# Layer norm factors in PSUM, all norms of tiles 1 to 3 on VectorE, and a reordered first tile

## The edit

The first and the second norm's factors of a tile are copied into a few columns of the read projection's PSUM slot, and VectorE makes zn and xn of tiles 1 to 3 with an operation that takes the factor from there, broadcast along the row; GpSimd makes no norms of these tiles. The read projection into that slot now waits until xn is done. Besides, the first tile is reordered. The products of beta with the projection weights are summed on VectorE from a broadcast copy of beta, not by TensorE. Wb and Wc are loaded ahead of W1 and turned on TensorE earlier. The first gates are summed and passed through the sigmoid in half tiles, and W2's magnitudes are summed later. In tile 0 the sigmoid behind the logarithm is made as half of one plus a tanh, between the first gelus, with one more VectorE operation per half of the channels; the initial state is doubled and the result halved to fit.

```diff
             sp.wait_ge(piece_loaded[PIECES - 2], 16)
-            sp.dma_start(w1_rows.rearrange("p (f d) -> p f d", d=D),
-                         W1.rearrange("(f p) d -> p f d", p=P)).then_inc(w1_loaded, 16)
             for i, w in ((1, Wb), (2, Wc)):
                 sp.dma_start(w_proj[:, i * KB:(i + 1) * KB, :],
                              w.rearrange("(k p) d -> p k d", p=P)).then_inc(proj_loaded[i], 16)
+            sp.dma_start(w1_rows.rearrange("p (f d) -> p f d", d=D),
+                         W1.rearrange("(f p) d -> p f d", p=P)).then_inc(w1_loaded, 16)
             for k in range(KB):
                 sp.dma_start(w2_rows[:, k * FF:(k + 1) * FF], W2[k * P:(k + 1) * P, :]).then_inc(w2_loaded[k], 16)
...
-            def second_norm(t):
...
-                for s in range(SUBS):
-                    nc.gpsimd.tensor_scalar(zn[:, s, :], tile_rows(t, s, 1), minus_mean[:, t, s:s + 1],
-                                            rsqrts[:, t, 1, s:s + 1], ALU.add, ALU.mult).then_inc(zn_done, 1)
...
+            act.dma_start(beta_rows[:], beta.rearrange("(a d) -> a d", a=1).broadcast_to([P, D])
+                          ).then_inc(beta_loaded, 16)
...
+            def first_gates():
...
+                for h in range(2):
+                    for e in range(KB):
+                        act.wait_ge(first_gate_summed, KB * h + e + 1)
+                        mm = nc.scalar.activation(gate[0][:, e, h * HALF:(h + 1) * HALF], first_gate(h, e), ACT.Sigmoid,
+                                                  bias=bias_gate[:, e:e + 1], scale=1.0 / PROJ_SCALE)
+                        mm.then_inc(gate_done if h == 1 else first_gate_done, 1)
...
+            def balance(e):
+                act.wait_ge(log_done, e + 1)
+                nc.scalar.activation(keep[:, e, :], keep[:, e, :], ACT.Tanh, scale=0.5).then_inc(keep_done, 1)
...
-            act.wait_ge(bias_ready, 1)
-            gates(0)
+                                     scale=(0.5 if t == 0 else 1.0) / (PROJ_SCALE * PROJ_SCALE)).then_inc(mixed_done, 1)
+            first_gates()
             high_first(0, x_turned, x_turn_slot[0], x_hi, x_hi_first)
-            log(0, 0)
+            for k in range(KB):
+                half = slice(k * FF, (k + 1) * FF)
+                magnitude_sums(1 + k, w2_rows[:, half], magnitudes[:, half], w2_loaded[k])
             high_first(1, x_turned, x_turn_slot[1], x_hi, x_hi_first)
-            log(0, 1)
-            keeps(0)
+            for e in range(KB):
+                log(0, e)
...
-                    if f >= 1:
+                    if t == 0 and f < KB:
+                        balance(f)
+                    elif t == 0 and f < G_BUFFERS:
+                        g_high(t, f - KB)
+                        if f == G_BUFFERS - 1:
+                            g_high(t, f - 1)
+                    elif f >= 1:
                         g_high(t, f - 1)
-                    if t + 1 < TILES and f == (3 if t == 0 else 1):
+                    if t + 1 < TILES and f == (4 if t == 0 else 1):
                         high_z(t + 1)
...
-            def sum_beta(dst, j0, j1):
-                pe.wait_ge(beta_weighted, KB if j0 == 0 else 2 * KB)
-                for j in range(j0, j1):
-                    for k in range(KB):
-                        mm = nc.tensor.matmul(dst[:, j - j0:j - j0 + 1], w_beta[:, k, j * P:(j + 1) * P], ones[:],
-                                              start=(k == 0), stop=(k == KB - 1))
-                mm.then_inc(beta_summed, 1)
...
+                for e, low_z in ((0, False), (1, False), (0, True), (1, True)):
+                    if low_z:
+                        pe.wait_ge(z_lo_first, h + 1)
+                    elif h == 1 and e == 1:
...
+                        pe.wait_ge(mean_floored, 1)
...
+                            mm = nc.tensor.matmul(first_gate(h, e), w[:, k, e * P:(e + 1) * P], z[:, half_subs(h), k, :],
...
-            pe.wait_ge(pool_consts, 4)
-            keep_warm(16)
-            turn_weights(slot[0], 0, 1)
+            pe.wait_ge(pool_consts, 2)
+            keep_warm(14)
+            pe.wait_ge(par_loaded, 16 * 6)
+            nc.tensor.transpose(slot[1][:, 0:NPAR], par_rows[:], ident[0:NPAR, 0:NPAR]).then_inc(par_turned, 1)
             keep_warm(8)
-            pe.wait_ge(par_loaded, 16 * 7)
-            nc.tensor.transpose(slot[1][:, 0:NPAR], par_rows[:], ident[0:NPAR, 0:NPAR]).then_inc(par_turned, 1)
-            pe.wait_ge(rsqrts_done, 1)
-            keep_warm(12)
-            for h in range(2):
-                pe.wait_ge(zn_done, HSUBS * (h + 1))
-                turn_half(h, zn, slot[2 + h], z_turned)
-                if h == 0:
-                    sum_beta(slot[1][:, HALF + KB:HALF + 2 * KB], 0, KB)
+            turn_weights(turned_first, 0, 1)
+            keep_warm(4)
+            pe.wait_ge(zn_done, HSUBS)
+            turn_half(0, zn, slot[2], z_turned)
+            pe.wait_ge(gamma_ready, 1)
+            turn_weights(turned_rest, 1, 3)
+            pe.wait_ge(zn_done, SUBS)
+            turn_half(1, zn, slot[3], z_turned)
             pe.wait_ge(proj_lo, KB)
             pe.wait_ge(par_ready, 1)
             pe.wait_ge(z_hi_first, 1)
             project_gates_half(0)
-            pe.wait_ge(bias_ready, 1)
-            average_magnitude(0, 1, slot[1][:, HALF:HALF + 1])
-            turn_weights(slot[2], 1, 3)
+            average_magnitude(0, 1, slot[2][:, HALF:HALF + 1])
             pe.wait_ge(z_hi_first, 2)
-            pe.wait_ge(mean_floored, 1)
             project_gates_half(1)
             pe.wait_ge(xn_done, HSUBS)
-            pe.wait_ge(z_lo_first, 2)
             turn_half(0, xn, x_turn_slot[0], x_turned)
-            pe.wait_ge(gate_done, 1)
+            pe.wait_ge(xn_done, SUBS)
+            pe.wait_ge(first_gate_done, KB)
+            pe.wait_ge(proj_lo, 2 * KB)
+            turn_half(1, xn, x_turn_slot[1], x_turned)
+            pe.wait_ge(gate_done, KB)
+            project(0, in_slot, KB).then_inc(in_summed, 1)
             average_magnitude(1, 1 + KB, slot[0][:, HALF:HALF + 1])
-            pe.wait_ge(proj_lo, 2 * KB)
-            pe.wait_ge(beta_weighted, 2 * KB)
-            project(0, in_slot, KB).then_inc(in_summed, 1)
-            pe.wait_ge(gate_done, 2)
-            pe.wait_ge(xn_done, SUBS)
-            turn_half(1, xn, x_turn_slot[1], x_turned)
-            pe.wait_ge(mean_floored, 2)
-            sum_beta(slot[0][:, HALF + KB:HALF + NPROJ], KB, NPROJ)
             pe.wait_ge(x_lo_first, 1)
             project(0, read_slot, 2 * KB).then_inc(read_summed, 1)
...
-                        pe.wait_ge(w1_turned, 32)
-                        pe.wait_ge(x_lo_first, 2)
+                        pe.wait_ge(w1_turned[0], 16)
+                        pe.wait_ge(x_hi_first, 2)
                         if f == 0:
 
                             pe.wait_ge(decay_done, KB)
-                            pe.wait_ge(bias_ready, 2)
+                            pe.wait_ge(mean_floored, 2)
+                        else:
+                            pe.wait_ge(x_lo_first, 2)
...
+                    pe.wait_ge(w1_turned[1], 16)
...
+                passes = [(k, n) for k in range(KB) for n in range(2)]
...
+                    passes = [(k, n) for n in range(2) for k in range(KB)]
+                for k, n in passes:
+                    if t == 0 and f == 0 and (k, n) == (0, 1):
+                        pe.wait_ge(x_lo_first, 2)
...
+                if e == (1 if t == 0 else 0) and t + 1 < TILES:
+                    pe.wait_ge(xn_done, SUBS * (t + 2))
                 project(t, read_slot, 2 * KB + e).then_inc(read_summed, 1)
...
-                    if f == (4 if t == 0 else 5):
+                    if f == 5:
                         project_in(t, 1)
-                    if f == 5:
+                    if f == (6 if t == 0 else 5):
                         project_read(t, 1)
...
-            def first_norm(t):
+            def norms(t):
...
+                dve.wait_ge(gate_done, KB * t)
...
+                    dve.wait_ge(read_done, 1)
+                nc.vector.tensor_copy(read_slot[:, 0:2 * SUBS], rsqrts[:, t, :, :].rearrange("p n s -> p (n s)")
+                                      ).then_inc(rsqrts_placed, 1)
+                dve.wait_ge(rsqrts_placed, t)
+                dve.wait_ge(moments_done, 4 * t + 8)
+                if t == 1:
+                    dve.wait_ge(z_turned, 2)
...
+                    dve.wait_ge(z_hi_made, t - 1)
+                    dve.wait_ge(z_lo_made, t - 1)
...
-                for s in range(SUBS):
-                    norm(xn, 0, t, s, xn_done)
+                for dst, at, done in ((zn, SUBS, zn_done), (xn, 0, xn_done)):
+                    for s in range(SUBS):
+                        nc.vector.scalar_tensor_tensor(dst[:, s, :], tile_rows(t, s, 1), minus_mean[:, t, s:s + 1],
+                                                       read_slot[:, at + s:at + s + 1].broadcast_to([P, D]),
```

(147 more changed lines are left out.)

38 lines of the change are left out of this document (12 added, 26 removed).

## The program it belongs to

```python
xn = layernorm(x)                     # x: 4 tiles of 1024 rows x 256
Z  = layernorm(xn) * gamma + beta
A  = sigmoid(Z @ Wa.T + ba);  P = cumprod(A, axis=1)
Bx = Z @ Wb.T + bb;           S = cumsum(Bx / (P + 1e-8), axis=1)
attn = (Z @ Wc.T + bc) * (P * (h0 + S)) + xn
ffn  = gelu(xn @ ternary(W1).T + b1) @ ternary(W2).T + b2
out  = x + attn + ffn                 # ternary(W) rounds W / mean|W| to -1, 0, 1
```

## The kernel as it stood

| what | us |
|---|---|
| median of 3 runs (204.3 to 204.39) | 204.31 |
| the profiled execution | 205.98 |
| span of its profile | 203.9 |
| TensorE matmul busy | 196.8 |
| ScalarE busy | 139.8 |
| GpSimd busy | 137.3 |
| VectorE busy | 134.4 |

### Profiler output for the unedited kernel

The page is one execution under the profiler, slowest core; times in us unless marked ns, Lnnn a source line. Parts: engine busy times, 40 slices in busy tenths (PEclk is TensorE's granted clock), DMA queues, the critical chain, the costliest instruction groups (busy, mean ns, idle before and its releaser), DMA issues.

```text
span 203.9 us, 3151 instructions
## 1 busy us (share of the span) xinstructions
PE 196.8 (97%) x1232; PEld 123.4 (61%) x1232; DVE 134.4 (66%) x184; ACT 139.8 (69%) x133; POOL 137.3 (67%) x131
## 2 busy tenths in 40 slices
PE   5699999999999999999999999999999999999994
PEld 4485664445858844444689744444689744446994
DVE  3886999999999587779996446867172225281023
ACT  2149999996967979956947579948978057729100
POOL 1647998999999899793989815674980035655600
PEclk9999999999999999999999999999999999999999
DMA  6996279550555414051631315053801300000014
GB/s 178 275 334 196 51 188 211 171 101 2 113 99 103 154 51 93 13 103 26 117 66 51 103 56 103 0 103 59 150 0 51 130 28 0 0 0 3 0 60 146
DMA packets 39961, 18.81 MB, mean 92 GB/s; under 512 B 29686, under 2 KB 39692, under 8 KB 39948
## 3 DMA queue, kind: packets, MB, share of 16 engines
q1 hardware_dynamic: 39904, 18.62, 36.7%
q10 hardware_dynamic: 44, 0.01, 0.0%
HBM read 7.09 MB, written 4.19 MB: 55 GB/s over the span
## 4 chain that ended last, share of the span: by engine, by line
PE 73%; POOL 8%; ACT 6%; DVE 6%; DMA 2%; issue 2%; SPq 1%; ACTq 0%; POOLq 0%
PE slot L663 25%; PE slot L563 23%; PE slot L649 19%; POOL g_lo L373 4%; PE slot L656 3%; ACT g_hi L478 2%; DMA gelu<-in_L_attn_Wa_dram 2%; DVE keep L838 2%; POOL zn L330 2%; ACT g_lo L426 2%; PE slot L584 2%; POOL rsqrts L317 1%; DVE bn L734 1%; ACT gelu L498 1%; SPq L235 1%
## 5 line engine op out<-in xcount | busy, mean ns | idle before, releaser
L373 POOL TENSOR_TENSOR g_lo<-gelu,g_hi 128x1024 f16<-128x1024 f32 x32 | 73.3, 2314 | 40.9 <-ACT g_hi L478 40.8
L498 ACT ACTIVATE gelu<-slot,par 128x1024 f32<-128x1024 f32 x32 | 35.6, 1113 | 29.6 <-PE slot L649 29.5
L649 PE MATMUL slot<-x_hi,w1T 128*128 128x512 f16 x128 | 38.1, 379 | 0.0
L649 PE MATMUL slot<-x_lo,w1T 128*128 128x512 f16 x128 | 38.1, 379 | 0.0
L663 PE MATMUL slot<-w2T,g_lo 128*128 128x256 f16 x256 | 33.2, 273 | 0.0
L478 ACT CAST g_hi<-gelu 128x1024 f16<-128x1024 f32 x32 | 32.8, 1040 | 0.0
L663 PE MATMUL slot<-w2T,g_hi 128*128 128x256 f16 x256 | 28.9, 273 | 0.5 <-ACT g_hi L478 0.5
L877 DVE TENSOR_TENSOR rows<-slot,rows 128x512 f32<-128x512 f32 x15 | 10.3, 690 | 28.5 <-PE slot L656 27.0
L663 PEld LDWEIGHTS slot<-w2T,g_hi 128*128 128x128 f16 x256 | 24.9, 98 | 4.7 <-ACT g_hi L478 1.1
L663 PEld LDWEIGHTS slot<-w2T,g_lo 128*128 128x128 f16 x256 | 25.0, 98 | 2.8
L563 PE MATMUL slot<-z_hi,w_hi 128*128 128x512 f16 x88 | 22.6, 379 | 0.1
(11 more groups left out here) (91 smaller groups left out, 255.9 us busy)
## 6 DMA issues: line engine op xcount, KB each, us to landing
out_dram<-rows SPq DMA_DIRECT2D x15, 256.0 KB, 2.1
rows<-in_L_attn_X_dram SPq DMA_DIRECT2D x3, 1024.0 KB, 6.4
rows<-in_L_attn_X_dram SPq DMA_DIRECT2D x4, 256.0 KB, 3.5
g_hi<-in_L_ffn_W_dram SPq DMA_DIRECT2D x1, 1024.0 KB, 6.5
gate<-in_L_ffn_W_dram SPq DMA_DIRECT2D x2, 512.0 KB, 7.9
gelu<-in_L_attn_Wa_dram SPq DMA_DIRECT2D x1, 256.0 KB, 4.8
gelu<-in_L_attn_Wb_dram SPq DMA_DIRECT2D x1, 256.0 KB, 6.8
gelu<-in_L_attn_Wc_dram SPq DMA_DIRECT2D x1, 256.0 KB, 6.9
```

The costliest lines, as they stand in the source:

```text
L373: nc.gpsimd.tensor_tensor(g_lo[:, f, :], gelu[:, f % G_BUFFERS, :], g_hi[:, f, :], ALU.subtract).then_inc(g_lo_done, 1)
L498: nc.scalar.activation(gelu[:, f % G_BUFFERS, :], slot[f % 2][:], ACT.Gelu, bias=par[:, B1 + f:B1 + f + 1], scale=1.0 / ROW_SCALE).then_in ...
L649: mm = nc.tensor.matmul(dst[:, c], w1T[:, f, k, :], xs[:, half_subs(half), k, :], start=(k == 0 and n == 0), stop=(k == KB - 1 and n == 1))
```

## Measured

Slower: a run takes 2.0% more time than it did.

The changed kernel took 208.88 us (median of 4 runs, 207.92 to 209.82), the kernel before beside it 204.35: 1.0198 of the time, 95% interval 1.0116 to 1.0281. A gain of 2.1 us was forecast; the change lost 4.5.

The account below looks back on a forecast made before the run. TensorE was taken to bound the kernel, the time moving with tile 1's start: 43.2 + 25.7 = 68.9 us instead of 70.65, gaining 1.8 us, up to 3 with an earlier recurrence. Expected 202.2 us, 200.3 to 203.8 in 8 of 10 cases.

Parts of the forecast that it names:

- where it is decided: Start of tile 1: tile 0's second read projection waits for xn of tile 1; tiles 1 to 3 and the tail stay.
- the factor in PSUM frees the norms from GpSimd: VectorE's norms of tile 1: all 16 some 5.5 us with the factor in PSUM, against 9.29 for 8 before.
- one named way to a slower kernel: PSUM factor not freeing norms: 16 take 18.6 us, xn done near 56, some 215 us; slower overall got 0.08.
- the start of the norms: VectorE in tile 0: norms still begin near 37.6 us, an earlier recurrence offset by one more operation.
- the end of xn: VectorE in tile 0: xn of tile 1 done at 43.2 us, after some 5.5 us for 16 norms.
- The recurrence was to begin 1.2 us earlier: VectorE in tile 0, ahead of xn: the recurrence starts about 1.2 us earlier.
- up products 3 us: TensorE in tile 0: up products begin about 3 us earlier, as beta's sums go and zn's transposes start earlier.
- The added operation of 1.28 us: VectorE's recurrence in tile 0, ahead of the norms: one operation of 1.28 us more.
- one norm: VectorE: one norm of 256 columns takes 0.34 us, from a PSUM operation of 1.28 us for 1024 columns.
- the predicted start of tile 1: TensorE: 43.2 + 25.7 = 68.9 us instead of 70.65, a gain of 1.8 us.

## Afterwards

### Why the prediction was wrong

**The main cause.** The change lets TensorE wait in tile 0 for xn of tile 1, 3.34 us in the trace, since VectorE has the norms done only at 47.6 us; the wait comes ahead of a projection on the path that sets the start of tile 1, which moved from 70.65 to 73.19 us. With that projection put one up product later the wait was 1.63 us and the time 205.88 us instead of 208.88; in its runs at full clock it took 205.3. With TensorE's gaps filled by idle products, matmuls whose result nobody reads, so that its clock stays up, the kernel still waited 3.43 us and took 207.27 us, 3.0 more than before; unfilled it took 209.23 beside it, 208.60 without its longest run, and 207.45 in its one run at full clock. So about 3 us of the loss are there at full clock, with the late norms and their wait, and 1.3 to 2 us go with TensorE's granted clock.

**Right: where it is decided.** The prediction said that the second read projection of tile 0 would wait for xn, and that tiles 1 to 3 would keep their length: 133.2 us from the start of tile 1 to the end, 133.25 before.

**Right: the factor in PSUM frees the norms from GpSimd.** Eight norms took 3.2 us while GpSimd worked, in every kernel that had them; eight with the factor in SBUF took 9.29 us before, and 12.22 in the reordered tile. That the factor in PSUM might not free them was the prediction's one named way to a slower kernel, and it did not happen. The Trainium skill ("SBUF — State Buffer", section "Who interferes with whom") says that a VectorE instruction with at most one SBUF input, outside the two-port modes, does not contend with GpSimd; the 3.2 us agree.

**Wrong: the step that failed is the start of the norms, and with it the end of xn.** They were put at 37.6 and 43.2 us and seen at 41.27 and 47.6. A second trace of the same kernel has them at 39.99 and 46.3 us; TensorE came to the projection there at 43.14 us, so that nearly all of its 3.35 us of waiting is xn's lateness of 3.1 us. The terms of that step:

- The recurrence was to begin 1.2 us earlier than before, and up products 3 us. Both came so only where W1 landed in time: the reorder loads W1 behind Wb and Wc, and ScalarE sums its magnitudes ahead of the second half of z. In the second trace W1 was there at 14.44 us, the statistics of tile 1 began at 27.62 us after 28.77 before, and up products at 27.30 after 30.31. In the first W1 was there at 15.72 us, and all of this came 1.28 us later. But TensorE and VectorE moved together, so this term moved the start of tile 1 and not the wait.
- The moments of tile 1, eight operations of 128x8, took 3.1 us instead of 1.2 in both traces, and the prediction had nothing for that. W2's rounding on GpSimd, moved later by the reorder, lay across them: one operation of 0.16 us took 1.01, and each slow one ended within 0.03 us of an operation of GpSimd. With W2 left unrounded they took 0.9. But then ScalarE's tanh was what VectorE waited for; in the profiled change that tanh was done at 33.25 us and the operation that needs it began at 34.62, so that by an estimate from these two at most 1.4 us were to be had. The same section of the Trainium skill says that a VectorE `tensor_scalar` in a two-port mode contends with GpSimd, and that the loser blocks; the 1.01 us agree.
- The added operation of 1.28 us was in the sum. With it left out the wait fell from 3.34 to 2.03 us.
- The copy of the factors into PSUM was not in the sum. From the recurrence's first operation to the norms 6.65 us passed in both traces, where the 4.90 us of before and the added operation make 6.18.

**Mis-sized: one norm.** 0.40 us and not the 0.34 scaled from 1024 columns; 16 norms and the copy of the factors are 6.6 us, not 5.5.

**Mis-taken: the base.** The gain of about 2 us was read from an execution of before that took 205.98 us, and taken off a median of 204.31. By that trace alone the predicted start of tile 1, 68.9 us, makes 68.9 + 133.25 us of span and, with the 2.1 us outside the span, 204.2 us: no gain on the median. No run shows that a shorter execution would gain as much.

**Missed: the clock.** The prediction had no term for it. The kernel before ran at full granted clock (2.4 GHz) in 30 of 33 runs beside the experiments; the change was under it in 7 of 8. In the first trace of the change it fell to the lower level (1.2 GHz) after gaps ahead of the first z:

```profile
8.00:10.00 2.00, 1.61 (x8) 0.65 0.81 250
10.00:12.00 2.00, 1.45 (x7) 0.50 0.95 311
```

There the eight transposes of z took 1.97 us and not 1.04. This fall lay off the path: the second z was turned at 15.75 us, and ScalarE, which had to take it on, was at W1's sum until 17.6 us. In the second trace the clock fell behind the 3.35 us of waiting, on the path, and the projection took 4.2 us instead of 2.6. So the mean clock of a run does not tell its time: the change took 207.92 and 208.20 us at 0.983, and 209.57 and 209.82 at 0.992. The Trainium skill ("TensorE: Matmul & The Clock Gate", section "What's actually happening") has the gate set by how busy TensorE has been recently; the falls behind gaps, and none with the gaps filled, agree.

**The reorder, not the norms, loses.** The norms alone, in the old order of tile 0, took 205.48 us beside 204.53, with a wait of 1.0 us; the interval of that ratio still holds no change. The reorder alone, with the old norms, took 211.68 us: TensorE then waits 6.3 us for the recurrence. What was taken from TensorE in tile 0 was not what tile 0 waits for; VectorE was, and the reorder gave it one operation more per half of the channels and a collision with GpSimd.

Left open: why executions of before differ. At full clock the spans of the filled kernel and of before differ by 1.5 us in their traces (205.4 and 203.9), the medians by 3.0, and the 1.67 us by which the profiled execution of before lies over its median would close that, but none of the shorter executions has a trace. Open too is what an earlier W1 alone is worth: with W1 loaded first the kernel took 211.66 us, as TensorE then waits 1.95 us for Wc and its clock falls behind that.

### What to carry to other kernels

A new wait on the busiest engine must be priced by the queue of the engine it waits for, small operations included: work out from the rows when that queue reaches it, and which other engine's work will have slid across it. If the wait can't go, put independent work ahead of it: one up product moved ahead took 1.7 us off the wait here. A gap on TensorE can cost twice, once as time and once as clock behind it, so fill it where it can't be closed: here idle products took 1.3 to 2 us off. And read a gain and the time it is taken from in the same execution, as the profiled execution of before lay 1.67 us over the median.

### What the runs showed of the hardware that was not expected

- An operation of 128x8 on VectorE went from 0.16 to 1.01 us beside a GpSimd operation of 128x1024 and ended 0.03 us after it; with two more such, eight small operations cost 1.9 us more, in rows that look negligible on the page of the profile.
- Waits of equal length left the clock up or brought it down: behind 3.34 us the projection's first four products took 1.02 us in one run, behind 3.35 us 1.86 in another.
- The same load of W1, 1 MB, was there at 15.72 us in one execution of the changed kernel and at 14.44 in another, and up products, moments and norms all moved by the same 1.28 us.
